# A graph network's kernel: every step's due time replaced, zero products ahead of the last post products, an earlier table load for the last sigmoids, token weights first on ScalarE's queue

## The chip, the cores and the metric

The kernel runs on one core of a Trainium2 chip. The metric is the device time of one execution in microseconds (us). Engines: PE (TensorE), DVE (VectorE), ACT (ScalarE), POOL (GpSimd) and SP (SyncE, which only issues transfers).

## The reference

32 graphs of 256 nodes with 64 features, and a symmetric 0/1 adjacency. Two layers, each added to its input and normalised over the features:

```python
# layer 0, per node n over its neighbours m (adj > 0)
h_mod = concat(x[n], x[m]) @ W_pre + b_pre
m = concat(mean, max, min, std of h_mod over the neighbours)
m_all = concat(m, m * log(deg + 1) / 4.86, m * 4.86 / log(deg + 1))
x = layernorm(x + concat(x, m_all) @ W_post + b_post)
# layer 1
m = relu(relu(x @ W1 + b1) @ W2 + b2)
msg = relu(adj @ m)
gi, gh = msg @ W_ih.T + b_ih, x @ W_hh.T + b_hh
r, z = sigmoid(gi_r + gh_r), sigmoid(gi_z + gh_z)
n = tanh(gi_n + r * gh_n)
x = layernorm(x + (1 - z) * n + z * x)
```

## The kernel before

The 32 graphs go in 16 pairs; in a pair the graphs are b = 0 and 1. All that a pair needs is cut into steps, named (name, b, t). Maximum and minimum over the neighbours are taken with tables: the nodes are cut into groups of five, and for each group DVE builds the maximum over every subset of its five nodes in four doublings (TABLE b.1 to b.4, L1064). PE turns the tables (TP b.t, L645), 13 tiles for a graph. Products with the adjacency (M b.t, L657) and a relu on ACT (L890) make one-hot columns of which subset each node has, and PE selects (SELECT d, L666): a burst of 16 products makes two slots of main_ps. Of the 13 slots of a graph the first is copied to `ext` by ACT (FIRST b, L898 by its helper L841), the others are folded in by DVE with a maximum over 128x1024 (FOLD b.i, L1052, 24 per pair). Then `ext` is halved twice (EXT b.0 and b.1, L1072, L1078).

main_ps holds three slots, so a burst waits until the slots that it writes over are folded. The rest of PE's products (all but SELECT) go in turn to two banks of pool_ps, each of which ACT empties: step k waits for step k - 2 to be emptied. Those steps are V (node values, L633, L635), SQ (sums over the neighbours, L616), MST (the mean and the deviation turned, L625), U (the post products, L704 to L706), HT (h turned, L713), M1, M2, MSG (the second layer, L725, L736, L750), GA and GB (its gates, L767), and W_TURN, W_GRU and W_SUM (weights, once).

POOL computes the statistics (STAT), narrows the adjacency to bf16 (NARROW), adds up the biases (BIAS, once, L1251 to L1263) and does the elementwise parts of both layers (AMP, ATT, YPART, YH, ROOTH, H, M2R, RH, NARG, MINUS, PLUS, ZPART, YO, ROOTO, OUT); in the last pair those of `LATE` are DVE's. ACT has STD (a root), LOG, SQH and SQO (squares) and NEW (a tanh) besides. DVE has VARH, CENTRE and VARO (sums over features), JOIN and CENTRE_W (weights, once).

The order on each engine is fixed by tables written out in the code (L70 to L144): each step has three due times, for the middle, the first and the last pair, `in_order` adds 40 for each pair and sorts. Each engine runs its own sorted list in order; semaphores hold the steps to their data. One layer's steps of a pair are spread over several pairs of time, so the list of a middle pair holds steps of up to four pairs before it.

Ahead of the first pair PE runs 11 zero products (L605) and then waits for `first_in`, 64 from four transfers: `wc_pm` from SP (L528) and the three parts of `w_tok` from ACT (L1033 to L1035), the first of which follows a wait for one memset. In the last pair it runs zero products ahead of HT (30), M1 (2), M2 (2), MSG (7) and GB (2), L798.

Of the kernel before, what the change touches and what calls it, by code (L numbers as in the profile page):

```python
# [1366 lines left out]
```

## Time and profile before

| | us |
|---|---|
| median of 3 runs | 662.48 (660.83 to 664.8) |
| the profiled execution | 660.98 |
| its span, first to last instruction | 659.2 |
| PE busy | 599.4 (91%) |
| DVE busy | 595.9 (90%) |
| ACT busy | 484.7 (74%) |
| POOL busy | 371.2 (56%) |
| folds on DVE (L1052), 384 of 1.223 | 469.5 |
| table loads of the roots on ACT (L854), 30 of 1.283 | 38.5 |

The span is in 40 slices; the busy shares of all of them:

```profile
PE   7888999999999999999999999999999999998782
DVE  4999999999999999999999999999999999998933
PEclk8999999999999999999999999999999999999987
```

A digit is the busy share of a slice in tenths; PEclk is TensorE's granted clock, in tenths of full speed. The first slice and the last three differ from the rest. A wait in brackets in the rows below is the idle time of the engine just before an instruction, with what released it.

### The profile page before, as it was taken

The page shows a single profiled execution, that of the slowest core. Times are in us where ns is not written, and L with a number is a line of the kernel's source. Part 1 is how long each engine was busy: PE and PEld are TensorE (multiplying, and loading weights), DVE is VectorE, ACT ScalarE, POOL GpSimd, SP SyncE. Part 2 cuts the span into 40 slices and gives each one's busy share as a digit, 9 for nine tenths or more (in the row PEclk, how much of TensorE's full clock was granted, in tenths as well). Part 3 has the DMA queues.
Part 4 walks back from the last instruction along what each step waited for, and adds up shares of the span by engine and source line. Part 5 has one row for each costly group of instructions (what it writes and reads, how often), then busy time and mean ns, then how long its engine had stood idle before and what let it go on. Part 6 is the DMA issues. An engine that isn't in the chain of part 4 may idle for free.

```text
span 659.2 us, 16419 instructions
## 1 busy us (share of the span) xinstructions
PE 599.4 (91%) x5723; PEld 413.3 (63%) x5725; DVE 595.9 (90%) x696; ACT 484.7 (74%) x981; POOL 371.2 (56%) x671
## 2 busy tenths in 40 slices
PE   7888999999999999999999999999999999998782
...
DVE  4999999999999999999999999999999999998933
...
PEclk8999999999999999999999999999999999999987
...
DMA packets 22844, 14.64 MB, mean 22 GB/s; under 512 B 12266, under 2 KB 22636, under 8 KB 22764
## 3 DMA queue, kind: packets, MB, share of 16 engines
...
q14 instruction: 32, 0.26, 0.1%
...
## 4 chain that ended last, share of the span: by engine, by line
PE 63%; DVE 18%; issue 9%; POOL 6%; ACT 4%; POOLq 0%; DVEq 0%; ACTq 0%
PE main_ps L666 27%; DVE ext L1052 14%; PE pool_ps L657 6%; PE pool_ps L767 4%; PE pool_ps L645 4%; PE pool_ps L704 3%; PE pool_ps L706 3%; PE pool_ps L705 3%; PE main_ps L605 2%; PE pool_ps L633 2%; PE pool_ps L635 2%; PE pool_ps L750 2%; PE pool_ps L616 2%; DVE ext_h L1072 1%; PE pool_ps L725 1%
## 5 line engine op out<-in xcount | busy, mean ns | idle before, releaser
L1052 DVE TENSOR_TENSOR ext<-main_ps,ext 128x1024 f32<-128x1024 f32 x384 | 469.5, 1223 | 32.9 <-PE main_ps L666 18.3
L666 PE MATMUL main_ps<-onehot,tab_t 32*128 32x256 f32 x3328 | 243.8, 403 | 24.4 <-DVE ext L1052 20.3
L666 PEld LDWEIGHTS main_ps<-onehot,tab_t 32*128 32x128 f32 x3328 | 149.5, 184 | 85.3 <-DVE ext L1052 56.3
L890 ACT ACTIVATE onehot<-pool_ps,mbias 128x512 f32<-128x512 f32 (+1 forms) x224 | 144.3, 653 | 34.5 <-PE pool_ps L657 32.7
L657 PE MATMUL pool_ps<-adjt_all,match 128*128 128x256 bf16 x448 | 85.5, 277 | 10.7 <-ACT u_p L906 6.0
L841 ACT ACTIVATE tab_t<-pool_ps 128x512 f32<-128x512 f32 (+1 forms) x128 | 64.2, 513 | 29.3 <-PE pool_ps L645 27.7
L1064 DVE TENSOR_TENSOR table<-table,c_val 128x104 f32<-128x104 f32 (+3 forms) x128 | 76.7, 600 | 4.9 <-ACT c_val L841 4.6
L645 PE MATMUL pool_ps<-ident,table 128*128 128x128 f32 x416 | 71.5, 286 | 3.6 <-DVE table L1064 1.3
L657 PEld LDWEIGHTS pool_ps<-adjt_all,match 128*128 128x128 bf16 x448 | 31.3, 97 | 59.2 <-ACT onehot L890 15.2
L645 PEld LDWEIGHTS pool_ps<-ident,table 128*128 128x128 f32 x416 | 47.1, 141 | 27.0 <-ACT onehot L890 8.9
L489 POOL TENSOR_TENSOR r_h<-n_parts,rz 128x256 f32<-128x256 f32 x15 | 10.9, 726 | 79.4 <-ACT n_parts L937 79.4
L841 ACT ACTIVATE ext<-main_ps 128x1024 f32<-128x1024 f32 x32 | 32.8, 1025 | 9.7 <-PE main_ps L666 9.7
L767 PE MATMUL pool_ps<-w_gru,mh 128*128 128x256 f32 x128 | 38.0, 393 | 1.1 <-ACT mh L928 0.9
L854 ACT ACT_TABLE_LOAD x30 | 38.5, 1283 | 0.5
L616 PE MATMUL pool_ps<-c_sq,adj_f 128*128 128x129 f32 x256 | 36.2, 285 | 0.3 <-ACT tab_t L841 0.2
L1268 POOL TENSOR_TENSOR adjt_all<-adj_f,zero 128x512 bf16<-128x512 f32 x32 | 33.2, 1038 | 4.7 <-DVE wc_pm L1205 4.7
L704 PE MATMUL pool_ps<-w_ext,ext_r 128*128 128x192 f32 x128 | 33.8, 346 | 2.3 <-DVE ext_r L1078 2.1
L616 PEld LDWEIGHTS pool_ps<-c_sq,adj_f 128*128 128x128 f32 x256 | 31.8, 195 | 5.7 <-issue 3.6
L1275 POOL TENSOR_SCALAR log_c<-log_deg 128x4 f32<-128x4 f32 x16 | 3.8, 235 | 51.2 <-ACT log_deg L945 51.2
L906 ACT ACTIVATE u_p<-pool_ps 128x384 f32<-128x384 f32 x32 | 15.7, 490 | 22.1 <-PE pool_ps L706 21.5
L705 PE MATMUL pool_ps<-w_ms,ms_t 128*128 128x192 f32 x128 | 31.9, 332 | 0.0
L706 PE MATMUL pool_ps<-w_x,x_t 65*128 65x192 f32 x128 | 31.9, 330 | 0.0
...
## 6 DMA issues: line engine op xcount, KB each, us to landing
...
```

What stands on the lines that cost most here:

```text
L616: i = pe.matmul(pool_ps[:, c + nh * N:c + nh * N + 2 * D + 1], adj_fp[:, half, r], c_sq[b][:, half, :], start=(half == 0), stop=(half == H ...
L645: i = pe.transpose(pool_ps[:, c + (t - t0) * P:c + (t - t0 + 1) * P], table[b][:, GT * t:GT * (t + 1), :].rearrange("p g c -> p (g c)"), i ...
L657: last = pe.matmul(pool_ps[:, c + (t % 2) * N:c + (t % 2 + 1) * N], match[:, i, :], adj_of(q, b)[:, half, :], start=(n == 0), stop=(n == l ...
L666: return pe.matmul(main_ps[:, at:at + N], tab_t[b][rows, i * P:(i + 1) * P], onehot[i // 2][rows, t * N:(t + 1) * N], start=True, stop=True)
L704: pe.matmul(o, ext_r[:, r], w_ext[:], start=True, stop=False)
L705: pe.matmul(o, ms_t[b][:, r], w_ms[:], start=False, stop=False)
L706: i = pe.matmul(o, of_pair(x_t, q, b)[:, r], w_x[:], start=False, stop=True)
L767: pe.matmul(o, mh[:, b * N + nh * P:b * N + (nh + 1) * P], w_gru[b][:], start=True, stop=False)
L841: return act.activation(o, i, ACT.Copy)
L890: act.activation(onehot[d][:, 0:n], pool_ps[:, c:c + n], ACT.Relu, bias=mbias[:]).then_inc(emptied, 1)
L1052: dve.tensor_tensor(ext[b][:], main_ps[:, c:c + 2 * BANK], ext[b][:], ALU.max).then_inc(folded, 1)
L1064: dve.tensor_tensor(table[b][:, :, n:2 * n], table[b][:, :, 0:n], v, ALU.max).then_inc(tabled, 1)
```

## The change

Four things. All due times are replaced, so that the order of steps on every engine is another. The zero products of the last pair are keyed by name and graph, eight are added ahead of U 1, they write to bank 4 of main_ps instead of bank 0, and they wait for all folds but the last two. A sigmoid of one column stands ahead of GA's waits in the last pair. ACT's three transfers of `w_tok` start without a wait, the bias row last, and `wc_pm` has a semaphore of its own, on which DVE waits alone.

The orders that the tables give, in a middle pair (a prime is the next pair, a minus the one before, two minuses the one before that):

```
PE before  S0 M0.5 GA-- S1 GB-- M1.0 S2 U1- TP0.2 S3 TP1.0 SQ1 M1.2 S4 MST0 TP1.1 TP0.3 S5 TP1.3 V0' M1.1
           S6 SQ0' M1.3 S7 TP1.2 M0.0' S8 HT- V1' M1- S9 M1.4 U0 MST1 M0.2' M1.5 S10 M1.6 M2- TP0.0' S11 ...
PE after   S0 M0.5 GA-- S1 GB-- M1.0 S2 TP0.2 U1- M1.2 S3 SQ1 TP1.0 S4 MST0 TP0.3 TP1.3 M1.1 S5 TP1.1 V0'
           S6 SQ0' M1.3 S7 MST1 TP1.2 M0.0' S8 HT- V1' M1- S9 M1.4 U0 M0.2' M1.5 S10 M1.6 M2- TP0.0' S11 ...
DVE before F0.1 F0.2 EXT1.1- F0.3 F0.4 T1.4 F0.5 VARO F0.6 ... F0.11 T0.1' F0.12 VARH EXT0.0 CENTRE0 F1.1 ...
DVE after  F0.1 EXT1.1- F0.2 T1.3 F0.3 F0.4 T1.4 F0.5 ... F0.10 VARO F0.11 VARH T0.1' F0.12 EXT0.0 CENTRE0 F1.1 ...
ACT before ... V0' SQH M1.1 FIRST1 SQ0' M1.3 STD1 TP1.2 M0.0' ... GA GB STD0 M1.0 SQO U1 TP0.2 ...
ACT after  ... V0' STD1 FIRST1 SQ0' M1.3 MST1 TP1.2 M0.0' ... GA GB SQO M1.0 TP0.2 U1 M1.2 STD0 SQ1 ...
```

At the start:

```
PE before  V0 W_TURN M0.0 M0.2 TP0.0 V1 S0 M0.1 SQ0 TP0.3 S1 TP0.1 M0.3 M0.6 M0.4 M0.5 S2
PE after   W_TURN V0 V1 M0.0 M0.5 TP0.0 M0.2 S0 M0.1 SQ0 TP0.1 S1 TP0.2 M0.4 S2
DVE before T0.1 T0.2 T0.3 T0.4 JOIN T1.1 F0.1 T1.2 F0.2 F0.3 T1.3 F0.4
DVE after  T0.1 T0.2 T0.3 T0.4 T1.1 T1.2 JOIN F0.1 F0.2 F0.3 F0.4 T1.3
```

In the last pair:

```
PE before  S0 U1- M0.6 S1 TP0.3 M1.0 SQ1 M0.3 S2 TP1.0 TP0.2 S3 ... S8 GA- GB- S9 M1.6 S10 S11 MST1 S12 U0 U1
PE after   S0 TP0.2 U1- S1 MST0 M0.2 S2 M0.3 SQ1 M0.6 S3 ... S9 M1.5 GA- S10 GB- S11 MST1 S12 U0 U1
DVE before F0.11 CENTRE1 F0.12 F1.1 EXT0.0 F1.2 EXT0.1 ... AMP ATT YPART YH VARH H VARO
DVE after  CENTRE0 F0.11 CENTRE1 F0.12 EXT0.0 F1.1 F1.2 ... AMP ATT YPART VARO YH CENTRE0 VARH CENTRE1 H
POOL before ... YH- STAT1.0 PLUS MINUS ROOTH- H- ... RATT ROOTO OUT ZPART YO ROOTH
POOL after  ... YH- NARG MINUS ROOTH- PLUS ROOTO H- OUT STAT1.0 ... ZPART YO RATT ROOTO OUT ROOTH
```

The rest of the diff, with the first and some of the changed due times:

```diff
-IDLE_BEFORE = {'HT': 30, 'M1': 2, 'M2': 2, 'MSG': 7, 'GB': 2}
+IDLE_BEFORE = {("U", 1): 8, ("HT", 0): 30, ("M1", 0): 2, ("M2", 0): 2, ("MSG", 0): 7, ("GB", 0): 2}
...
-    ("W_GRU", 0, 0): (-535.67, -502.50, -455.73), ("W_TURN", 0, 0): (-535.37, -572.87, -544.92),
-    ("V", 0, 0): (-530.51, -594.46, -529.96), ("SQ", 0, 0): (-526.95, -539.52, -525.94), ("M", 0, 0): (-524.05, -556.48, -524.92),
...
+    ("W_TURN", 0, 0): (-614.65, -714.01, -618.58), ("V", 0, 0): (-536.77, -605.36, -538.33),
...
+        values_in = sem("values_in")
...
-        FIRST, WEIGHTS, GRU, LAYERS = 4 * 16, 7 * 16, 6 * 16, 6 * 16
+        FIRST, WEIGHTS, GRU, LAYERS = 3 * 16, 7 * 16, 6 * 16, 6 * 16
...
-            sp.dma_start(wc_pm[0:D, 0:D], w_pre[D:2 * D, :]).then_inc(first_in, 16)
+            sp.dma_start(wc_pm[0:D, 0:D], w_pre[D:2 * D, :]).then_inc(values_in, 16)
...
-                    pe.matmul(main_ps[:, 0:BANK], idle[:, 0:P], idle[:], start=True, stop=True)
+                    pe.matmul(main_ps[:, 4 * BANK:5 * BANK], idle[:, 0:P], idle[:], start=True, stop=True)
...
-                    if q.j == NPAIR - 1 and name in IDLE_BEFORE:
-                        idle_products(IDLE_BEFORE[name])
+                    if q.j == NPAIR - 1 and (name, b) in IDLE_BEFORE:
+                        pe.wait_ge(folded, folds_before(2 * SLOTS * NPAIR - 2))
+                        idle_products(IDLE_BEFORE[name, b])
...
             def gates_out(q, k, c, t0):
+                if q.j == NPAIR - 1 and t0 == 0:
+
+                    act.activation(blank[:, 1:2], blank[:, 0:1], ACT.Sigmoid)
...
-            act.wait_ge(v_pre, 1)
-            act.dma_start(w_tok[D:D + 1, D:2 * D], row(b_pre)).then_inc(first_in, 16)
             act.dma_start(w_tok[0:D, 0:D], w_pre[D:2 * D, :]).then_inc(first_in, 16)
             act.dma_start(w_tok[0:D, D:2 * D], w_pre[0:D, :]).then_inc(first_in, 16)
+            act.dma_start(w_tok[D:D + 1, D:2 * D], row(b_pre)).then_inc(first_in, 16)
+            act.wait_ge(v_pre, 1)
             copy(blank[:, 1:2], blank[:, 0:1])
...
-            dve.wait_ge(first_in, FIRST)
+            dve.wait_ge(values_in, 16)
```

## Rows read from the trace of the kernel before

**Rows 1.** The page's first part: busy time of each engine, share, instructions

```profile
PE 599.4 (91%) x5723; PEld 413.3 (63%) x5725; DVE 595.9 (90%) x696; ACT 484.7 (74%) x981; POOL 371.2 (56%) x671
```

**Rows 2.** Timeline of DVE, a middle pair (start, us, engine, line, operation, [idle before])

```profile
409.93 5.05 DVE L1052 TENSOR_TENSOR ext<-main_ps,ext 128x1024 f32<-128x1024 f32 x4 [0.32 <-PE main_ps L666]
...
415.45 1.22 DVE L1052 TENSOR_TENSOR ext<-main_ps,ext 128x1024 f32<-128x1024 f32 x1 [0.29 <-PE main_ps L666]
416.59 0.41 DVE L1084 TENSOR_REDUCE stats_h<-squares_h 128x4 f32<-128x256 f32 x1
416.91 0.68 DVE L1072 TENSOR_TENSOR ext_h<-ext 128x512 f32<-128x512 f32 x1
...
418.01 2.48 DVE L1052 TENSOR_TENSOR ext<-main_ps,ext 128x1024 f32<-128x1024 f32 x2
...
428.21 5.06 DVE L1052 TENSOR_TENSOR ext<-main_ps,ext 128x1024 f32<-128x1024 f32 x4 [0.20 <-PE main_ps L666]
433.42 2.48 DVE L1052 TENSOR_TENSOR ext<-main_ps,ext 128x1024 f32<-128x1024 f32 x2 [0.15 <-PE main_ps L666]
...
447.68 5.05 DVE L1052 TENSOR_TENSOR ext<-main_ps,ext 128x1024 f32<-128x1024 f32 x4 [0.32 <-PE main_ps L666]
```

**Rows 3.** Timeline of the start, all engines, and a doubling in the middle

```profile
5.96 1.20 PE L633 MATMUL pool_ps<-x_t,wc_pm 65*128 65x256 f32 x2
...
8.00 0.11 PEld L774 LDWEIGHTS pool_ps<-ident,w_tok 65*64 65x64 f32 x1 [0.58 <-DMA ident<-in_ident]
...
15.63 1.02 ACT L841 ACTIVATE ext<-main_ps 128x1024 f32<-128x1024 f32 x1 [1.05 <-PE main_ps L666]
...
17.78 0.81 POOL L1263 TENSOR_TENSOR b_row<-b_res,zero 1x384 bf16<-1x384 f32 x1
17.82 2.00 DVE L1064 TENSOR_TENSOR table<-table,c_val 128x208 f32<-128x208 f32 x1
...
383.91 0.36 DVE L1064 TENSOR_TENSOR table<-table,c_val 128x208 f32<-128x208 f32 x1
```

**Rows 4.** Timeline of PE, a middle pair: MST 1, M 0.2', SELECT 7

```profile
387.85 0.44 PE L625 MATMUL pool_ps<-ident,m_s 128*128 128x128 f32 x2
388.55 0.67 PE L657 MATMUL pool_ps<-adjt_all,match 128*128 128x256 bf16 x4 [0.26 <-ACT u_p L906]
...
416.73 1.15 PE L666 MATMUL main_ps<-onehot,tab_t 32*128 32x256 f32 x16
```

**Rows 5.** Timeline of DVE, the last pair's folds

```profile
596.15 3.79 DVE L1052 TENSOR_TENSOR ext<-main_ps,ext 128x1024 f32<-128x1024 f32 x3 [0.64 <-PE main_ps L666]
...
610.02 1.22 DVE L1052 TENSOR_TENSOR ext<-main_ps,ext 128x1024 f32<-128x1024 f32 x1 [1.34 <-PE main_ps L666]
```

**Rows 6.** Windows: stretch, busy time by engine (instructions), PEclk, DMA share, GB/s

```profile
629.00:630.00 1.00, 1.00 (x5) 1.00 (x4) 0.00 (x0) 0.42 (x1) 0.72 (x1) 0.50 0.06 16
```

**Rows 7.** Timeline of the end, all engines

```profile
622.96 3.73 DVE L1052 TENSOR_TENSOR ext<-main_ps,ext 128x1024 f32<-128x1024 f32 x3
...
623.85 0.59 PE L704 MATMUL pool_ps<-w_ext,ext_r 128*128 128x192 f32 x2
...
625.58 0.49 PE L706 MATMUL pool_ps<-w_x,x_t 65*128 65x192 f32 x2
...
628.17 0.89 PE L704 MATMUL pool_ps<-w_ext,ext_r 128*128 128x192 f32 x2 [2.09 <-DVE ext_r L1078]
...
632.09 6.42 PE L605 MATMUL main_ps<-idle 128*128 128x512 bf16 x29
...
637.17 0.43 DVE L465 TENSOR_TENSOR h<-y_h,stats_h 128x256 f32<-128x256 f32 x1 [1.74 <-POOL stats_h L1285]
...
646.40 1.28 ACT L936 ACT_TABLE_LOAD   x1 [1.20 <-PE pool_ps L768]
...
647.54 0.27 PE L768 MATMUL pool_ps<-b_parts,ones_p 128*128 128x256 bf16 x1
...
648.50 0.41 ACT L937 ACTIVATE n_parts<-pool_ps 128x256 f32<-128x256 f32 x1
```

More of the change, by code:

```diff
@@ L96 @@
+    ("SELECT", 0, 6): (-494.71, -498.23, -485.15), ("SELECT", 0, 7): (-493.17, -496.70, -479.97),
+    ("SELECT", 0, 8): (-490.57, -488.04, -477.09), ("SELECT", 0, 9): (-484.73, -486.49, -473.72),
+    ("SELECT", 0, 10): (-480.42, -483.20, -469.48), ("SELECT", 0, 11): (-476.73, -478.67, -466.13),
+    ("SELECT", 0, 12): (-473.79, -473.74, -429.07),
 }
 ACT_STEPS = {
-    ("FIRST", 0, 0): (-507.78, -546.03, -504.35), ("STD", 0, 0): (-503.86, -525.02, -512.62),
-    ("FIRST", 1, 0): (-488.27, -493.90, -472.17), ("STD", 1, 0): (-485.37, -478.82, -452.14),
@@ L121 @@
-    ("FOLD", 1, 12): (-469.41, -470.54, -453.13), ("EXT", 1, 0): (-469.12, -468.19, -452.48),
-    ("EXT", 1, 1): (-467.03, -467.57, -448.48), ("VARH", 0, 0): (-451.86, -449.80, -430.43),
-    ("JOIN", 0, 0): (-442.34, -536.06, -494.10), ("CENTRE", 0, 0): (-366.37, -367.32, -349.86),
-    ("CENTRE", 0, 1): (-361.60, -360.93, -342.78), ("VARO", 0, 0): (-343.64, -341.23, -297.41),
+    ("CENTRE_W", 0, 0): (-644.00, -504.64, -378.65), ("TABLE", 0, 1): (-538.25, -693.36, -537.50),
+    ("TABLE", 0, 2): (-528.23, -573.77, -529.76), ("TABLE", 0, 3): (-524.67, -571.73, -528.16),
@@ new lines @@
+    ("FOLD", 0, 8): (-503.25, -519.21, -495.09), ("FOLD", 0, 9): (-502.39, -517.36, -493.63),
+    ("FOLD", 0, 10): (-501.47, -513.96, -493.31), ("FOLD", 0, 11): (-500.21, -511.90, -492.45),
+    ("FOLD", 0, 12): (-496.07, -510.73, -484.88), ("EXT", 0, 0): (-495.54, -499.49, -484.20),
+    ("FOLD", 1, 1): (-492.51, -503.02, -483.57), ("FOLD", 1, 2): (-492.03, -499.37, -479.13),
+    ("FOLD", 1, 3): (-490.16, -499.30, -478.40), ("EXT", 0, 1): (-489.13, -499.19, -473.10),
+    ("FOLD", 1, 4): (-483.26, -499.09, -478.23), ("FOLD", 1, 5): (-481.61, -494.50, -477.19),
@@ new lines @@
+    ("FOLD", 1, 6): (-481.57, -485.55, -473.83), ("FOLD", 1, 7): (-481.33, -483.05, -473.49),
+    ("FOLD", 1, 8): (-480.48, -481.30, -470.25), ("FOLD", 1, 9): (-479.50, -479.99, -463.69),
+    ("FOLD", 1, 10): (-478.51, -479.88, -460.44), ("FOLD", 1, 11): (-477.91, -477.24, -459.39),
+    ("FOLD", 1, 12): (-477.16, -476.27, -458.13), ("EXT", 1, 0): (-474.83, -472.19, -457.59),
+    ("EXT", 1, 1): (-471.34, -469.96, -457.33), ("VARH", 0, 0): (-459.79, -456.84, -411.11),
+    ("JOIN", 0, 0): (-451.39, -549.01, -418.89), ("CENTRE", 0, 0): (-373.04, -373.65, -260.18),
@@ L125 @@
+    ("CENTRE", 0, 1): (-366.78, -372.02, -237.05), ("VARO", 0, 0): (-341.11, -367.63, -219.72),
 }
 GPSIMD_STEPS = {
-    ("BIAS", 0, 0): (-617.54, -594.83, -616.15), ("NARROW", 0, 0): (-572.78, -602.09, -568.03),
-    ("NARROW", 1, 0): (-551.52, -569.92, -553.12), ("STAT", 0, 0): (-508.20, -550.29, -511.80),
-    ("STAT", 0, 1): (-502.99, -513.05, -506.98), ("STAT", 1, 0): (-494.39, -496.19, -487.83),
-    ("STAT", 1, 1): (-484.31, -485.27, -468.57), ("RATT", 0, 0): (-474.03, -477.64, -440.33),
@@ L131 @@
-    ("AMP", 0, 0): (-462.01, -460.14, -437.87), ("YPART", 0, 0): (-461.47, -457.13, -434.47),
[4 rows of a table removed]
-    ("PLUS", 0, 0): (-403.44, -419.73, -363.51), ("MINUS", 0, 0): (-402.35, -420.64, -366.83),
-    ("ZPART", 0, 0): (-391.98, -414.12, -357.63), ("YO", 0, 0): (-385.85, -391.48, -353.08),
-    ("ROOTO", 0, 0): (-316.88, -337.52, -244.06), ("OUT", 0, 0): (-315.30, -316.62, -196.15),
+    ("BIAS", 0, 0): (-672.43, -659.84, -693.21), ("NARROW", 0, 0): (-563.95, -659.87, -562.99),
+    ("NARROW", 1, 0): (-559.99, -609.47, -558.64), ("STAT", 0, 0): (-512.38, -563.96, -521.05),
```

51 lines of the change are left out of this document (22 added, 29 removed), and 39 rows, old and new, of tables (GPSIMD_STEPS, POOL_STEPS).

## The prediction

> **What bounds the kernel now.** I read the page first: DVE and PE are both busy nine tenths of the span, in nearly every slice [rows 1], so no engine total decides and the waits do. Then the timelines of DVE and PE over one steady pair. A fold (the maximum over 1024 columns, `fold`) takes 1.22 us; there are 24 per pair. The fold at 409.93 comes back at 447.68: a pair lasts 37.75 us. In it DVE waits for PE four times, 0.32 + 0.29 + 0.20 + 0.15 = 0.96 us [rows 2]; everywhere else the next fold is there and PE waits. So DVE bounds the middle, and all that an order can give there is 0.96 us a pair, less what it turns into new waits. The ends remain: the head up to the first fold, the last pair's folds, and a serial chain of about 31 us after the last fold.
>
> The order of an engine is its table sorted by due time; what follows compares the sequence before with the one after, engine by engine. Names are those of the tables; SELECT d is the d-th burst of 16 selecting products, FOLD b.i the i-th fold of graph b, a prime the next pair.
>
> **Head.** PE's first step becomes W_TURN instead of V 0. W_TURN needs `ident`, which is fifth on SyncE's queue; PE's weight load for it waited for that transfer until 8.00, while V 0 started at 5.96 [rows 3]. PE is in order, so V 0 slips to about 8.25: +2.3 us. The earlier token weights and the separate `values_in` give nothing: V 0 starts just as the 11 idle products end, and these stay. What is late next: V 0 feeds four TABLE steps, TP 0, SELECT 0 and FIRST. V 1 now lies in the shadow of the TABLE steps and no longer ahead of SELECT 0, which takes back about 1 us; but `onehots` of M 0.1 (0.7 us and PE's product ahead of it) goes ahead of `first_slot` on ScalarE: FIRST from 15.63 to about 17.2, FOLD 0.1 +1.6 us. Against it, TABLE 1.2 stood behind FOLD 0.1 and took 2.00 us, where the same form takes 0.36 in the middle; FOLD 0.2 came only behind its end, at 19.8 [rows 3]. It now runs ahead of FOLD 0.1, in DVE's idle time. FOLD 0.2 is then bound by FOLD 0.1, 17.2 + 1.03 + 1.24 = 19.5: -0.3 us. JOIN (three short operations) also moves into the idle time. If TensorE has the higher clock when SELECT 0 runs, it is -1.7; if V 0 runs at the lower one and nothing is taken back, +2. I take -0.3, by the nearer reading.
>
> GpSimd writes its rows of biases (17.78) while TABLE 1.2 takes 2.00 us [rows 3]. The Trainium skill (SBUF — State Buffer, its terms) says that VectorE and GpSimd hold a shared port pair for a whole instruction and the loser fully blocks. By that rule the 2.00 us would come back wherever TABLE 1.2 meets BIAS; in idle time it costs nothing, and the sum is the same by both.
>
> **Middle.** PE: MST 1 leaves the place behind U 0 (SELECT 9 to 10, the heaviest stretch) for the stretch behind SELECT 7, where PE has room. MST 1's transposes start at 387.85, and the next step starts at 388.55 after a wait for `u_p` [rows 4]; with the step gone, M 0.2' runs at once and only M 1.5 waits for `u_p`. I get 0.30 us per pair for SELECT 10, 11, 12, 0 to 4, which lie back to back on PE; so the waits of 0.20 and 0.15 go and FOLD 0.8 comes 0.30 earlier. The other moved steps (TP 0.2 and M 1.2, TP 1.0 and SQ 1) stay within the same stretch up to SELECT 4: zero.
>
> DVE: VARO moves from behind FOLD 0.5 to behind FOLD 0.10, and VARH ahead of FOLD 0.12. A reduction takes 0.32 us of the engine (416.59 to 416.91 [rows 2]). Both now fall between FOLD 0.8 and 0.12, where only 0.29 us was idle, so FOLD 0.12 comes 2 x 0.32 - 0.29 = 0.35, with rounding of gaps 0.4 us later counted from FOLD 0.8. Behind it is a fixed gap: SELECT 7 writes over the slot that FOLD 0.12 reads, so it waits for it (416.73 after the end at 416.67), and FOLD 1.1 waits for SELECT 7: 1.27 us at least. Before, VARH, EXT and CENTRE filled 1.34 us of it (418.01 - 416.67); now EXT and CENTRE fill 1.0 and DVE waits. Gain there 0.07, so FOLD 1.1 is 0.32 later counted from FOLD 0.8. Together: -0.30 + 0.32 = about 0 per pair. What MST 1 gave is given back at SELECT 7. Bounds: all of MST 1 kept, -0.30 x 14 = -4.2 us; on the other side +0.4 a pair, +5.6.
>
> ScalarE's order: STD 1 (a table load of 1.28, as in [rows 7], and 0.4 for the root) goes ahead of FIRST 1. FIRST 1 then ends about 1.0 us later, some 0.5 us before FOLD 1.1 wants it. The cover is SELECT 7's gap. SQ 0' and M 1.3 are queued behind STD 1 as well, and TP 1.2 and M 0' on PE wait for them; they end about when SELECT 8 is due (room below 0.1 us). GpSimd: STAT 1.0 goes behind YH and NARG (0.7 each), still over a microsecond before STD 1 reads it; H goes behind ROOTO, and HT keeps about 0.5 us. SyncE's loads of x for pair j now stand behind the adjacency of pair j + 1, whose wait is for SQ 0 of pair j - 1; x is still there half a pair ahead of V: zero. Likewise the partly exchanged NARROWs.
>
> **Last folds.** In the last pair the gap of SELECT 7 was nearly empty: FOLD 1.1 started at 610.02 after a wait of 1.34 [rows 5]. EXT 0.0 now stands in it instead of behind FOLD 1.1: -0.6 (its 0.68 at the engine's spacing). PE between SELECT 0 and 2 loses SQ 1, TP 0.3 and two M and gets TP 0.2 and MST 0, about 1 us less, so the wait of 0.64 at 596.15 goes [rows 5]; SELECT 1 comes 0.1 later than DVE wants it. H of the pair before no longer stands behind STAT 1.0 on GpSimd; I count nothing for it. Sum -1.15, taken as -1.2; between -3 (all waits there) and +1.5 (a new wait like the largest).
>
> **After the last fold.** U 0's products run from 623.85 to 626.07, 2.2 us; U 1's from 628.17 to about 632.05, 3.9 us: the granted clock is 0.50 in that stretch, the level of 1.2 GHz, after TensorE had stood idle from 626.1 to 628.1 [rows 6, 7]. Now eight zero products run in that gap. Thirty take 6.42 us, so eight take 1.7: from 626.07 to 627.8, ahead of U 1's start, and they delay nothing. The new wait on `folded` is for fold 382 of 384, the first of the last three, over by 622.96 + 3.73 / 3 = 624.2 [rows 7]; behind it on PE are only those products and U 1. U 1 at the full level takes 2.05: -1.85. If the clock falls nevertheless, 0; if the products overrun, up to +0.5.
>
> The chain to h counts from U 1: u_p, AMP to YH, squares, variance, root, h at 637.17 to 637.60, while the 30 products ahead of HT ended at 638.51. So the products, not h, set HT, with 0.9 us to spare. The new order puts VARO, ROOTO and OUT of pair 13 ahead of the last ROOTH, about 0.7 us on GpSimd: hidden by that spare time. HT moves with U 1's end.
>
> The sigmoids' table was loaded at 646.40 for 1.28 us, behind the products of GA. Now the load runs behind `message_out`, about 644.95 to 646.4 with its one-column sigmoid. But GB's products end only at 647.81 (647.54 + 0.27), so `n_parts` of GB can end at 648.6 instead of 648.91 [rows 7]: -0.3, not -1.28. PE is late next. The Trainium skill (ScalarE: Activation LUTs, What ACT_TABLE_LOAD costs) puts a switch at 1283 ns of load plus about 1380 ns of drain. The first figure is the row's; of a drain the trace shows none, the sigmoid follows the load at once. With a drain the estimate would still be bound by GB, as before.
>
> **Sum.** Head -0.3, middle 0, last folds -1.2, post products -1.85, table -0.3: -3.7 us. The profiled execution took 660.98 (span 659.2); the median of the three runs is 662.48. 662.48 - 3.7 = 658.8; the range 660.83 to 664.8 of the runs before is as wide as the effect. I take 658.7.
>
> **Rivals.**
> 1. The middle keeps what MST 1 gives, because DVE's gaps close better than by my count. For: DVE then waits for PE only once per pair. Against: SELECT 7's fixed gap. 14 x -0.30: 654.5. Chance 0.22.
> 2. The head is not taken back: W_TURN holds PE and the clock is low for V 0 and SELECT 0; +2 instead of -0.3: 661.0. Chance 0.15.
> 3. Slower: ScalarE becomes the bound at SELECT 8. STD 1's 1.7 us ahead of FIRST 1 and SQ 0' is covered by 0.5 and below 0.1 us; it decides once the root reaches ScalarE over 0.5 us late, or SQ 0' out is later than SELECT 7. At 0.6 us a pair it is +8.4: 667.1. Against: GpSimd has idle time ahead of it. Chance 0.13.
> 4. The zero products don't hold the clock: 660.6. Chance 0.10.
> My forecast has 0.40, its own range 657 to 660.5.
>
> Faster by over 0.5% (3.3 us, about what a measurement can tell from no change) is below 659.2: two thirds of my case and all of rival 1, 0.49. Slower is rival 3 for the most part and a tail of 2, 0.13. Within: 0.38. The range takes in rival 1 and the others but most of 3: 653.0 to 664.0.
>
> **What would show it.** First fold near 18.3 and second near 19.5; W_TURN the first product after the idle ones. A pair of 37.7 to 37.8 us with a wait of about 0.25 ahead of FOLD 1.1 and none at FOLD 0.12 (rival 1: 37.4; rival 3: 38.2 and more, with FIRST or SQ out ended late). The clock at 1.00 over U 1, and U 1 in 2 us. The table load ahead of GA's products, GB's `n_parts` 0.8 us after GB's last product. Wrong would be a middle that differs by over 0.1 us a pair either way.

## The result, and the profile after

The kernel after takes 652.03 us (median of 4 runs, 651.2 to 653.99); the kernel before, on the same chip, 661.7. The ratio is 0.9853, with an interval of 0.9822 to 0.9884: 9.7 us faster, where 3.7 was forecast, and below the low end of the range. The profiled span went from 659.2 to 650.5 us, 8.7 less.

Where they went can be read fold by fold: both kernels run the same 384 folds in the same order, so the k-th fold of one timeline of DVE stands against the k-th of the other (in a row of n folds they are spaced evenly).

| point | before | after | gained so far | since the point above | forecast |
|---|---|---|---|---|---|
| FOLD 0.12, first pair | 34.22 | 34.24 | 0.0 | 0.0 | -0.3 |
| FOLD 1.7, third pair | 125.04 | 122.99 | 2.05 | -2.05 | no term |
| FOLD 1.7, fifteenth pair | 579.29 | 574.58 | 4.71 | -2.66 | 0 |
| last fold | 625.47 | 618.23 | 7.24 | -2.53 | -1.2 |
| end of the span | 659.2 | 650.5 | 8.7 | -1.46 | -2.15 |

Each line is one execution of each kernel. The first came out near its term, but it isn't the same in every execution of after (see v0_filled and point 7 below); every other line missed its own. The rows that answer to those of before:

The page's first part, and DVE and TensorE's clock over 40 slices, of the kernel after [rows 1]:

```profile
PE 598.6 (92%) x5733; PEld 410.2 (63%) x5733; DVE 588.4 (90%) x696; ACT 478.4 (74%) x979; POOL 376.8 (58%) x671
DVE  4899999999999999999999999999999999999943
PEclk7999999999999999999999999999999999999997
```

The timeline of DVE in a middle pair of the kernel after [rows 2]:

```profile
413.07 0.69 DVE L1079 TENSOR_TENSOR ext_h<-ext 128x512 f32<-128x512 f32 x1
413.68 0.41 DVE L1096 TENSOR_REDUCE stats_o<-y_o 128x4 f32<-128x256 f32 x1
414.30 3.79 DVE L1059 TENSOR_TENSOR ext<-main_ps,ext 128x1024 f32<-128x1024 f32 x3 [0.21 <-PE main_ps L669]
...
424.23 7.69 DVE L1059 TENSOR_TENSOR ext<-main_ps,ext 128x1024 f32<-128x1024 f32 x6 [0.23 <-PE main_ps L669]
...
441.06 3.83 DVE L1059 TENSOR_TENSOR ext<-main_ps,ext 128x1024 f32<-128x1024 f32 x3 [0.36 <-PE main_ps L669]
...
461.81 5.05 DVE L1059 TENSOR_TENSOR ext<-main_ps,ext 128x1024 f32<-128x1024 f32 x4 [0.23 <-PE main_ps L669]
```

The wait ahead of FOLD 1.1 (0.21) and none at FOLD 0.12 are as foretold; DVE still waits nearly 1 us a pair, also at FOLD 1.7 and 1.11 (0.23 and 0.15), where the prediction had the waits go. Yet FOLD 1.7 comes back from 424.23 to 461.81: 37.58 us, not 37.75.

The timeline of the start of the kernel after [rows 3]:

```profile
7.02 0.22 PE L777 MATMUL pool_ps<-ident,w_tok 65*64 65x65 f32 x1 [1.83 <-DMA ident<-in_ident]
7.07 0.77 PE L636 MATMUL pool_ps<-x_t,wc_pm 65*128 65x256 f32 x2
...
17.27 1.02 ACT L845 ACTIVATE ext<-main_ps 128x1024 f32<-128x1024 f32 x1
...
18.32 1.23 DVE L1059 TENSOR_TENSOR ext<-main_ps,ext 128x1024 f32<-128x1024 f32 x1 [5.43 <-ACT ext L845]
19.73 2.48 DVE L1059 TENSOR_TENSOR ext<-main_ps,ext 128x1024 f32<-128x1024 f32 x2 [0.18 <-PE main_ps L669]
```

PE in the middle, and DVE in the last pair, of the kernel after [rows 4, 5]: MST 1 now stands behind SELECT 7, and FOLD 1.1 of the last pair (603.61) waits 0.54 us instead of 1.34, with EXT 0.0 in the gap ahead of it.

```profile
414.19 0.44 PE L628 MATMUL pool_ps<-ident,m_s 128*128 128x128 f32 x2
...
603.61 5.05 DVE L1059 TENSOR_TENSOR ext<-main_ps,ext 128x1024 f32<-128x1024 f32 x4 [0.54 <-PE main_ps L669]
608.96 3.79 DVE L1059 TENSOR_TENSOR ext<-main_ps,ext 128x1024 f32<-128x1024 f32 x3 [0.31 <-PE main_ps L669]
```

A window of the kernel after (columns as in [rows 6]), and the timeline of its end [rows 7]: the clock is 1.00 over U 1, and no table load stands ahead of the one-column sigmoid.

```profile
621.00:622.00 1.00, 0.71 (x4) 0.75 (x5) 0.87 (x3) 0.00 (x0) 0.72 (x1) 1.00 0.18 44
```

```profile
618.66 1.89 PE L608 MATMUL main_ps<-idle 128*128 128x512 bf16 x8
...
620.35 0.79 DVE L1085 TENSOR_TENSOR ext_r<-ext_h 128x256 f32<-128x256 f32 x1
621.28 0.56 PE L707 MATMUL pool_ps<-w_ext,ext_r 128*128 128x192 f32 x2 [0.73 <-DVE ext_r L1085]
...
636.53 0.19 ACT L937 ACTIVATE blank<-blank 128x1 f32<-128x1 f32 x1
...
640.89 0.43 DVE L498 TENSOR_TENSOR n_arg<-n_parts,r_h 128x256 f32<-128x256 f32 x1
...
641.72 0.42 ACT L965 ACTIVATE n_new<-n_arg 128x256 f32<-128x256 f32 x1 [1.40 <-DVE n_arg L498]
```

### The profile page after: what moved, and what is told of

It is laid out like the page before. It is cut to its first block, busy times and chain, and to the rows that moved or that the text cites. A ratio compares the mean times of both kernels' runs of the same rounds, so it can differ in the third digit from the quotient of the medians.

```text
span 650.5 us, 16435 instructions
## 1 busy us (share of the span) xinstructions
PE 598.6 (92%) x5733; PEld 410.2 (63%) x5733; DVE 588.4 (90%) x696; ACT 478.4 (74%) x979; POOL 376.8 (58%) x671
## 4 chain that ended last, share of the span: by engine, by line
PE 70%; ACT 11%; issue 8%; DVE 8%; DMA 1%; POOL 0%; SPq 0%; POOLq 0%; ACTq 0%; DVEq 0%
PE main_ps L669 28%; DVE ext L1059 7%; PE pool_ps L660 7%; PE pool_ps L648 6%; PE pool_ps L770 5%; PE pool_ps L619 4%; PE pool_ps L707 3%; PE pool_ps L709 3%; PE pool_ps L708 3%; ACT onehot L894 2%; ACT L965 2%; PE pool_ps L753 1%; PE pool_ps L638 1%; PE pool_ps L636 1%; PE pool_ps L728 1%
## 5 line engine op out<-in xcount | busy, mean ns | idle before, releaser
L660 PE MATMUL pool_ps<-adjt_all,match 128*128 128x256 bf16 x448 | 87.8, 278 | 11.3 <-ACT u_p L910 5.8
L845 ACT ACTIVATE tab_t<-pool_ps 128x512 f32<-128x512 f32 (+1 forms) x128 | 65.8, 514 | 28.5 <-PE pool_ps L648 27.4
L1071 DVE TENSOR_TENSOR table<-table,c_val 128x104 f32<-128x104 f32 (+3 forms) x128 | 71.7, 561 | 5.2 <-ACT c_val L845 4.9
L660 PEld LDWEIGHTS pool_ps<-adjt_all,match 128*128 128x128 bf16 x448 | 32.9, 97 | 60.3 <-ACT onehot L894 25.5
L1282 POOL TENSOR_SCALAR log_c<-log_deg 128x4 f32<-128x4 f32 x16 | 7.1, 446 | 56.8 <-ACT log_deg L952 56.7
L707 PE MATMUL pool_ps<-w_ext,ext_r 128*128 128x192 f32 x128 | 31.7, 329 | 0.7 <-DVE ext_r L1085 0.7
```

The source lines that it names most:

```text
L660: last = pe.matmul(pool_ps[:, c + (t % 2) * N:c + (t % 2 + 1) * N], match[:, i, :], adj_of(q, b)[:, half, :], start=(n == 0), stop=(n == l ...
L707: pe.matmul(o, ext_r[:, r], w_ext[:], start=True, stop=False)
L845: return act.activation(o, i, ACT.Copy)
L1071: dve.tensor_tensor(table[b][:, :, n:2 * n], table[b][:, :, 0:n], v, ALU.max).then_inc(tabled, 1)
```

## The experiments

Times below are medians; ratios are to the kernel before in runs on the same chip. The one-column sigmoid, the transfers or the eight products can be taken alone; the order can't be split by changing single due times at will, as PE and ScalarE then wait for each other. So several kernels keep both tables and cut the run in three stretches by the old due times:

```diff
     def place(n, j):
-        middle, first_, last_ = steps[n]
-        return SPAN * j + (first_ if j == 0 else last_ if j == NPAIR - 1 else middle)
+        t = [SPAN * j + steps[n][k + (1 if j == 0 else 2 if j == NPAIR - 1 else 0)] for k in (0, 3)]
+        part = (t[0] >= CUTS[0]) + (t[0] >= CUTS[1])
+        return part, t[TAKE[part] == "A"]
...
+CUTS, TAKE = (-410.0, 75.0), "ABB"
```

### The parts, one at a time

**start_order** (`TAKE` "ABB"):

> The kernel before, with the order of after up to the end of about the second pair of graphs, and the order of before from there on (cut at a due time of -410 by the old tables, about 105 us of real time). Ledger theory: fold by fold, after stood 2.05 us ahead at fold 1.6 of the third pair and nothing ahead at fold 0.12 of the first; the gain belongs to the order of the second and third pair, -0.9 by the end of the second pair and about -2.0 by the end of the third. As the cut lies at the third pair, -0.9 to -1.5 us. The prediction's step (only the head matters, -0.3): within -0.3. Chance theory: the fold at 125.04 came 0.85 us late by an event of that one execution and not by the order; then fold 0.7 of the third pair is -0.9 and what lies behind is the same as in before.

659.7 us, ratio 0.998 (0.996 to 0.9999). Ahead by 0.63 us at the first fold of the third pair, 1.0 at FOLD 1.7 of the third pair, 1.43 at FOLD 1.7 of the last. The gain is the order's and not an event of one execution: from FOLD 0.12 of the first pair to FOLD 1.7 of the third it takes 90.8 us in before and in seven more profiles with the old start (90.3 to 92.1 in the other three), and 88.7 to 88.8 in all eight profiles with the whole new order. The trace of the kernel before shows where PE stood still there, in its timeline:

```profile
114.06 0.66 PE L645 MATMUL pool_ps<-ident,table 128*128 128x128 f32 x4 [0.24 <-ACT sums L847]
...
115.23 1.15 PE L666 MATMUL main_ps<-onehot,tab_t 32*128 32x256 f32 x16 [0.20 <-DVE ext L1052]
116.83 0.44 PE L713 MATMUL pool_ps<-ident,h 128*128 128x128 f32 x2 [0.46 <-ACT tab_t L841]
```

0.90 us of waits, two of them for ScalarE; in the same stretch after has one of 0.18, for DVE. The prediction had looked at this stretch of neither order.

**middle_order** (`TAKE` "BAB"):

> The kernel before, with the order of after only between the third and the fifteenth pair of graphs (cuts at due times of -410 and 75). Spacing theory: a fold that follows a fold starts 1.28 us after it, one that another operation follows gives the engine over after 1.14 us; after has 14 and not 16 fold-to-fold steps in a pair, so a pair takes 37.60 and not 37.75 us, and twelve pairs give -1.8 us. Prediction's step: what MST 1 gives is given back at SELECT 7, 0 us, pair 37.75. Rival 1 of the prediction: pair 37.4, -4.2 us.

659.7 us, ratio 0.9978 (0.9963 to 0.9994). A pair takes 37.60 us (FOLD 1.7 at 426.42 and 464.03); 2.23 us ahead at the end of the stretch, 0.35 lost at the hand-over to the old order (the pair there takes 38.19, in before 37.84). The size of the pair is that of the spacing theory, but see gap_moves_new.

**end_order** (`TAKE` "BBA"):

> The kernel before, with the order of after only from the last pair's folds on (cut at a due time of 75, about 580 us), no zero products ahead of U 1. Ledger theory: the folds behind 579 us give -2.5 us (the waits of 0.39, 0.57, 0.64, 0.40 and 1.34 us on DVE become 0.45, 0.34, 0.54 and 0.31), nothing after the last fold: -2.5 us. Prediction's step: -1.2 us.

659.45 us, ratio 0.9979 (0.9953 to 1.0004). The last fold at 623.97: 1.5 us earlier than before, where after gains 2.5 in the same stretch. The interval leaves no gain just possible. The three parts give 1.43 + 1.90 + 1.67 = 5.0 us at FOLD 1.7 of the last pair; the whole order gives 7.4. Most of the 2.4 us between them is lost where the two orders meet: from FOLD 1.7 of the fifteenth pair to the last fold end_order takes 43.62 us, as after does (43.64; before 46.18), but the pair ahead of that, at the cut, takes 38.76 instead of 37.84, which is 0.92; middle_order loses its 0.35 there; and at the first cut start_order's pair takes 38.10, after's 37.43. These three are 1.9 us. So a stretch of the new order needs the new order beside it.

**order_alone** (all due times, nothing else):

> The kernel before with all due times of after and nothing else: no zero products ahead of U 1, no early sigmoid, token weights as before. Ledger theory: last fold 7.2 us earlier, as in after, since none of the three other parts lies ahead of it; after the last fold as in before: -7.2 us, 654.2. By the prediction: order alone -1.5, the eight products -1.85, the table -0.3. Rival: the eight products and the early load are worth 1.5 us only with the new order; then order alone is -7.2 +- 0.5.

653.67 us beside 661.18, ratio 0.9881 (0.9864 to 0.9898): -7.5 us. The order carries about four fifths of the change.

**eight_products** (the diff's zero products and their wait, in the kernel before):

> The kernel before with one part of the change: eight zero products ahead of U 1, into bank 4 and behind the wait for the folds. Clock theory: they hold the granted clock at 1.00, U 1 takes 2.05 instead of 3.9 us, the whole -1.85 us, and the folds are as before. Rival: the clock falls all the same, 0 us; or they overrun the halving of ext, up to +0.5.

661.76 us, ratio 1.0008 (0.999 to 1.0026): nothing. Its windows show why:

```profile
618.00:620.00 2.00, 0.71 (x16) 0.30 (x8) 1.92 (x2) 1.97 (x4) 0.34 (x1) 1.00 0.00 0
620.00:622.00 2.00, 1.87 (x16) 1.24 (x16) 1.30 (x2) 1.56 (x2) 1.92 (x4) 0.55 0.00 0
...
624.00:626.00 2.00, 2.00 (x17) 1.20 (x14) 1.18 (x2) 0.00 (x0) 1.75 (x3) 0.50 0.00 0
...
628.00:630.00 2.00, 1.94 (x11) 1.10 (x11) 1.75 (x4) 0.49 (x1) 0.00 (x0) 1.00 0.00 0
```

U 1 ran at the full clock, but the clock was at 0.50 from about 620.2 to 627, over the last two bursts: the last fold came 1.6 us later, about what U 1 gained. Ahead of that fall PE had waited 1.20 and 1.42 us for folds. The fall isn't the work of the zero products: PE has the same two waits in before, where the clock fell only at 628, and dve_spread (below), which has no such products, shows the fall at 620 in its windows, with U 1 at the full clock as well:

```profile
620.00:622.00 2.00, 1.75 (x16) 1.22 (x16) 1.42 (x2) 1.68 (x2) 1.92 (x4) 0.56 0.00 0
```

With the old order of the end the clock falls at the one place or the other, and the products fill only the second.

**after_without_eight** and **end_and_eight** (the products out of after; and into end_order):

> The kernel after without the eight zero products ahead of U 1. Clock theory of the prediction: U 1 runs at 1.2 GHz again, +1.85 us against after. Second theory: where the clock falls at the end differs from one execution to the next; with the order alone it fell at 620 in the profile and hit the last folds; on the median the eight products are then worth about 0.5 to 1 us. Third: 0.

> The kernel before with the order of after from the last pair on (the run end_order, 659.45 us) and the eight zero products. Clock theory: the new order keeps PE busier between 605 and 622 (waits of 0.61, 0.43 and 0.71 us instead of 1.20, 1.42 and 0.81), so the gap ahead of U 1 is the only one in which the clock falls, and the eight products fill it: 2 us below end_order, 657.3. Rival, the eight never do more than 0.5 on the median: 659.

654.28 us, ratio 0.988 (0.986 to 0.99), 2.2 above after; and 658.33, ratio 0.9954 (0.9933 to 0.9974), 1.1 below end_order, half of what was expected, and the two intervals overlap. With the new order of the end, PE's waits ahead of the last folds in after are these, where before had 1.20, 1.42 and 0.81:

```profile
614.38 0.44 PE L628 MATMUL pool_ps<-ident,m_s 128*128 128x128 f32 x2 [0.43 <-ACT n_parts L944]
615.53 1.15 PE L669 MATMUL main_ps<-onehot,tab_t 32*128 32x256 f32 x16 [0.71 <-DVE ext L1059]
```

In end_and_eight the clock stays at 1.00 until 649; in after_without_eight it is at 0.50 from 620 to 626, over U 1. So the products pay, 2.2 us in after, where the order has closed the gaps ahead of them; in the old order they gave nothing.

### Why a middle pair is 0.15 us shorter

**dve_spread** (three entries of DVE in the middle stretch):

```diff
-    ("TABLE", 1, 3): (-509.04, ...
-    ("EXT", 1, 1): (-467.03, ...
-    ("CENTRE", 0, 1): (-361.60, ...
+    ("TABLE", 1, 3): (-507.00, ...
+    ("EXT", 1, 1): (-468.50, ...
+    ("CENTRE", 0, 1): (-352.00, ...
```

> The kernel before; only DVE's order between the third and the fifteenth pair is changed, and only so that fewer folds follow each other: EXT 1.1 goes between FOLD 0.1 and 0.2, TABLE 1.3 between FOLD 0.2 and 0.3, CENTRE 0.1 between FOLD 1.4 and 1.5. Spacing theory (a fold behind a fold costs 1.28 us, a fold with another operation behind it 1.14): two fold-to-fold steps fewer in a pair, pair 37.75 - 0.28 = 37.47, twelve pairs -3.4 us. Rival, PE paces the pair and DVE's waits for PE take up whatever DVE saves: pair 37.75, 0 us, the waits of 0.32, 0.20 and 0.15 us grow by 0.28 together.

662.15 us, ratio 1.0021 (0.9997 to 1.0045); the pair is 37.75 us. Two rows of its timeline of DVE:

```profile
427.99 0.41 DVE L1134 TENSOR_TENSOR table<-table,c_val 128x104 f32<-128x104 f32 x1
...
437.26 1.23 DVE L1122 TENSOR_TENSOR ext<-main_ps,ext 128x1024 f32<-128x1024 f32 x1 [0.24 <-ACT ext L911]
```

The folds took 0.28 us less of a pair, but TABLE 1.1 took 0.41 instead of 0.26, FOLD 0.1 had a new wait of 0.24 for ScalarE, and DVE's waits are 0.97 in sum, in before 0.96. They did not grow by 0.28, as the rival had it. So this run alone doesn't decide what paces the pair; gap_moves_new below does, where a pair is as short as in after with DVE's order untouched. DVE's order isn't what makes it short. The chain of waits in the middle pair runs over PE for the most part; its line, before:

```profile
by line: PE main_ps L666 36.8%; DVE ext L1052 9.9%; PE pool_ps L657 8.2%; issue 5.1%; PE pool_ps L767 5.1%; PE pool_ps L645 4.9%; PE pool_ps L704 4.0%; PE pool_ps L706 3.5%; PE pool_ps L705 3.4%; PE pool_ps L616 2.4%; PE pool_ps L635 2.3%; 
```

**dve_of_after**, **mst1_alone** and **mst1_with_std1** (DVE's order; MST 1 at -483.95; MST 1 at -485.00 with STD 1 at -488.40):

> The kernel before; between the third and the fifteenth pair DVE alone has nearly the order of after (EXT 1.1 and TABLE 1.3 as in the run above, TABLE 0.4' behind FOLD 1.4, VARO behind FOLD 0.10, VARH ahead of TABLE 0.1'), PE, ScalarE and GpSimd keep that of before. Spacing theory: two fold-to-fold steps fewer (-0.28), EXT 0.0 now straight behind FOLD 0.12 (1.32 instead of 1.14, +0.18 in SELECT 7's gap): pair 37.6 to 37.7, -0.6 to -1.8 us. Prediction's step for VARO and VARH without MST 1: +0.32 a pair, +3.8 us, pair 38.07. PE rival: 0.

> The kernel before; only the step MST 1 of the middle pairs is moved, from behind U 0 to behind M 0.0' ahead of SELECT 8. Prediction's step: SELECT 10 to 12 and 0 to 4 come 0.30 us earlier, DVE's waits of 0.20 and 0.15 ahead of FOLD 1.7 and 1.11 go and nothing takes it back, as VARO and VARH stay: pair 37.45, 14 pairs -4.2 us. Rival: the stretch is not PE's alone; the fold-to-fold loop takes it back, at most -0.1 a pair.

> The kernel before; between the third and the fifteenth pair MST 1 is moved straight behind SELECT 7 on PE and ScalarE, and STD 1 ahead of FIRST 1 on ScalarE. MST 1 alone made a pair 0.56 us longer (38.31), with a wait of 1.09 us on PE ahead of it. Coupling theory: it waited for the root, which stood behind FIRST 1, SQ 0' and M 1.3 on ScalarE; with STD 1 ahead of them that wait goes and the pair is 37.75 or up to 0.15 shorter: 12 pairs, 0 to -1.8 us. Rival (the prediction's third case): FIRST 1, SQ 0' and M 1.3 now come late, PE waits for them instead, pair 38 and more, +3 us and more.

666.69 us (ratio 1.0074, 1.0051 to 1.0097), 670.79 (1.0135, 1.0108 to 1.0163) and 663.89 (1.0027, 1.0002 to 1.0051): all slower, pairs of 38.20, 38.31 and 37.97 us. Each runs into a step of another engine. Timelines of mst1_alone (PE), of dve_of_after (DVE), of mst1_with_std1 (PE):

```profile
423.82 0.44 PE L693 MATMUL pool_ps<-ident,m_s 128*128 128x128 f32 x2 [1.09 <-ACT tab_t L909]
```

```profile
429.82 0.72 DVE L1134 TENSOR_TENSOR table<-table,c_val 128x104 f32<-128x104 f32 x1
439.26 1.22 DVE L1122 TENSOR_TENSOR ext<-main_ps,ext 128x1024 f32<-128x1024 f32 x1 [0.24 <-ACT ext L911]
```

```profile
420.07 0.44 PE L695 MATMUL pool_ps<-ident,m_s 128*128 128x128 f32 x2 [0.55 <-ACT sums L917]
```

MST 1 waits for ScalarE's queue: the root it needs ends at 423.28, and the wait ends with the copy queued behind it (423.19, 0.58 us). With the root moved forward it waits for SQ 0' out. In dve_of_after TABLE 1.1, 0.26 us in before, takes 0.72 where it meets GpSimd's NARROW, in every pair of the stretch, and FOLD 0.1 waits for ScalarE as in dve_spread.

**gap_moves** and **gap_moves_new** (seven entries around SELECT 7, as in the diff; then the same seven with TP 1.1 at -492.45 instead of -492.60, so that NEW runs ahead of its copy on ScalarE):

```diff
-    ("MST", 1, 0): (-478.58, ...    ("M", 1, 1): (-489.52, ...    ("TP", 1, 1): (-494.22, ...
+    ("MST", 1, 0): (-485.00, ...    ("M", 1, 1): (-492.85, ...    ("TP", 1, 1): (-492.60, ...
-    ("STD", 1, 0): (-485.37, ...    ("SQH", 0, 0): (-450.14, ...  ("YH", 0, 0): (-452.89, ...
+    ("STD", 1, 0): (-488.60, ...    ("SQH", 0, 0): (-453.00, ...  ("YH", 0, 0): (-456.00, ...
-    ("TP", 1, 3): (-491.33, ...
+    ("TP", 1, 3): (-492.95, ...
```

> The kernel before; between the third and the fifteenth pair the steps around SELECT 7 stand as in after, all together: on PE M 1.1 ahead of SELECT 5, TP 1.1 behind it, MST 1 behind SELECT 7; on ScalarE SQH and M 1.1 ahead of V 0', STD 1 ahead of FIRST 1; on GpSimd YH ahead of STAT 1.0. DVE keeps the order of before. Group theory: ScalarE is freed of about 1.1 us (SQH 0.4, one-hot columns of M 1.1 0.7) just where STD 1 (1.7 us) goes, so FIRST 1 and SQ 0' are in time, PE's waits for SQ 0' out go, and the pair is 37.6 or less: 12 pairs, -1.8 us or more. Rival: DVE's order is needed too, pair 37.75 to 37.97.

> The kernel of gap_moves with one place changed: on ScalarE NEW stands ahead of TP 1.1's copy, as in after, and not behind it. Theory: ScalarE's serial work between SELECT 4 and SELECT 8 holds two table loads (tanh 1.28, root 1.28) and is what paces that stretch; NEW's load now falls into the 1.05 us in which ScalarE waited for TP 1.1. The copies of V 0' come at least 1 us earlier, the pair goes from 38.76 to between 37.6 and 37.75: 661 to 659.5 us. Rival: more of after's order is needed (DVE's, or NARROW 0 on GpSimd), pair 38 or more, 665 or more.

674.78 us, ratio 1.02 (1.0161 to 1.0239), pair 38.76; and 659.33, ratio 0.997 (0.9947 to 0.9993), pair 37.59, as FOLD 1.1 shows in its timeline of DVE:

```profile
416.80 2.48 DVE L1122 TENSOR_TENSOR ext<-main_ps,ext 128x1024 f32<-128x1024 f32 x2
...
454.39 2.48 DVE L1122 TENSOR_TENSOR ext<-main_ps,ext 128x1024 f32<-128x1024 f32 x2
```

The timeline of ScalarE in the one and in the other:

```profile
421.53 0.60 ACT L911 ACTIVATE tab_t<-pool_ps 128x512 f32<-128x512 f32 x1 [1.05 <-PE pool_ps L715]
422.14 1.28 ACT L1028 ACT_TABLE_LOAD   x1
423.44 0.42 ACT L1028 ACTIVATE n_new<-n_arg 128x256 f32<-128x256 f32 x1
```

```profile
410.79 1.28 ACT L1028 ACT_TABLE_LOAD   x1
412.09 0.42 ACT L1028 ACTIVATE n_new<-n_arg 128x256 f32<-128x256 f32 x1
412.41 0.58 ACT L911 ACTIVATE tab_t<-pool_ps 128x512 f32<-128x512 f32 x1
```

One place in ScalarE's queue makes 1.17 us a pair: the tanh's load falls either into its wait of 1.05 us for TP 1.1 or behind it, ahead of the copies of V 0' and the root. With it the group gives the pair of after, 37.59 beside 37.58, DVE's order left as it was. At FOLD 1.7 of the fifteenth pair that is 1.9 us of the 2.66: of the twelve pairs of before seven take 37.73 to 37.78 and five 37.84 to 38.17, of those of after ten take 37.57 to 37.62, and what makes the longer ones long isn't shown. (The Trainium skill, ScalarE: Activation LUTs, What ACT_TABLE_LOAD costs, adds about 1380 ns of drain to a load; here the tanh starts 0.02 us behind its load's end, and 1.28 is all that the rows charge.)

### The transfers, the head and the sigmoid

**after_old_transfers**, **after_v0_first**, **after_again**:

> The kernel after with the transfers and semaphores of before for the token weights. The run with the order alone stood 0.91 us ahead of after at fold 0.12 of the first pair, and kept 0.73 us of it up to the last fold; its V products ran at the full clock, after's at 0.50, where the zero products had ended about 0.5 us earlier. Theory: the earlier negation of wc_pm and transfers let PE fall idle earlier and cost 0.75 us: this run is 0.75 us faster than after. Prediction's step: nothing, 0. Rival: the clock in the head differs from one execution to the next, 0 on the median.

> The kernel after; in the first pair W_TURN is put behind V 1, so that V 0 doesn't wait for ident. Theory: V 0 starts at about 5.9 instead of 7.07 us, as in before; the tables follow, FOLD 0.1 comes 1.2 us or more earlier, and up to 1 us of it is left at the last fold. Rival: the same PE and DVE work up to fold 0.12 stays the bound (it stood at 34.2 us in both kernels though FOLD 0.1 differed by 1.64 us): 0.

> The kernel after as it is, for the spread of its times and of its clock beside the other three. Both theories: 652 us; where V 0 ran at 0.50 in the first profile (FOLD 0.1 at 18.32), it runs at the full clock in others and FOLD 0.1 stands at 17.2 to 17.7.

651.94 us (ratio 0.9848, 0.9824 to 0.9873), 651.01 (0.9836, 0.9813 to 0.9859) and 651.52 (0.9848, 0.9818 to 0.9878). The head's clock differs between executions of the very same kernel: in after's first profile it is 0.50 from about 7.5 us on, in after_again from about 10.8; the last folds are then 0.66 us apart. So the 0.73 us by which order_alone's last fold came ahead of after's were no effect of the transfers, which are worth nothing that these runs can tell. W_TURN ahead of V 0 costs 0.5 us by the medians of after_again and after_v0_first, 0.8 by their ratios; the intervals overlap.

**v0_filled** (seven more zero products in the first pair):

```diff
+IDLE_HEAD = {("M", 0, 0): 4, ("TP", 0, 0): 2, ("M", 0, 2): 1}
...
+                    if q.j == 0 and (name, b, t) in IDLE_HEAD:
+                        idle_products(IDLE_HEAD[name, b, t])
```

> The kernel after with W_TURN behind V 1 (as in after_v0_first, 651.01 us) and seven more zero products in the first pair, four ahead of M 0.0, two ahead of TP 0.0 and one ahead of M 0.2, where PE stood idle for 1.05, 0.41 and less. Clock theory: the clock stays at 1.00 up to SELECT 0 and beyond, where it was 0.50 from 9.2 to 16.8; SELECT 0 takes 1.15 instead of 2.09, SQ 0 1.06 instead of 1.61: fold 0.12 of the first pair 0.5 to 1.5 us earlier, 650. Rival: the products only delay M 0.0 and TP 0.0, up to +0.5, 651.5.

652.65 us, ratio 0.9859 (0.9831 to 0.9888): 1.6 slower than after_v0_first by the medians (their intervals overlap) and 1.1 slower than after_again on the same chip, although FOLD 0.1 came at 15.13, 2.1 us earlier than there. Its windows, and GpSimd in its timeline:

```profile
9.00:17.00 8.00, 7.19 (x67) 4.78 (x65) 4.07 (x8) 5.15 (x12) 3.94 (x7) 1.00 0.16 32
17.00:26.00 9.00, 5.09 (x52) 3.34 (x51) 8.03 (x8) 5.34 (x10) 7.84 (x15) 1.00 0.44 131
26.00:30.00 4.00, 4.00 (x29) 2.52 (x31) 1.92 (x2) 2.03 (x5) 3.75 (x8) 0.57 0.00 0
```

```profile
18.31 1.03 POOL L1344 TENSOR_TENSOR adjt_all<-adj_f,zero 128x512 bf16<-128x512 f32 x1
19.43 0.23 POOL L1295 TENSOR_SCALAR deg_m<-sums 128x2 f32<-128x2 f32 x1
21.77 1.33 POOL L1305 TENSOR_TENSOR var<-mq,m_sq 128x128 f32<-128x128 f32 x1
```

The products held the clock from 9 to 17, and then PE and ScalarE met GpSimd: the statistics start behind the biases and a NARROW at 19.43 (19.44 in after), whatever PE does; ScalarE's root waited 2.20 us for the variance, PE stood still 2.13 us ahead of 24.83, and the clock fell over the next bursts instead.

GpSimd doesn't explain why FOLD 0.12 of the first pair stands at 34.2 in both kernels. The statistics start at 19.4 to 19.9 in every profile, yet with the new start and W_TURN first FOLD 0.12 stands anywhere from 33.06 (after_without_eight) to 34.60 (start_order), 33.7 on the mean of seven profiles; with the old start it is 34.22 to 34.88, 34.4 on the mean of eleven. The new start is about 0.7 us earlier on the mean, and the 0.0 of the table is a late execution of after.

**after_no_sigmoid**:

> The kernel after without the one-column sigmoid. Trace theory: in end_and_eight, which hasn't got it, the gates' sigmoids follow with no table load either, since the new order puts the last root ahead; the stretch from the last fold to the end was 32.0 us there and 32.25 in after: this run is equal to after or up to 0.25 us faster, 651.3 to 651.8. Prediction's step: the early load gives 0.3, this run 0.3 slower.

650.98 us, ratio 0.9855 (0.9829 to 0.9881). From the last fold to the end of the span it takes 31.9 us (649.0 - 617.09), after 32.3. In the timeline NEW starts 0.12 us behind the end of n_arg, in after 0.40:

```profile
639.75 0.43 DVE L564 TENSOR_TENSOR n_arg<-n_parts,r_h 128x256 f32<-128x256 f32 x1
640.29 0.42 ACT L1028 ACTIVATE n_new<-n_arg 128x256 f32<-128x256 f32 x1 [1.10 <-DVE n_arg L564]
```

The sigmoid costs 0.3 us at NEW by the traces and gives nothing: the new order puts the last root ahead of the gates, and their table is loaded already. The ratios (0.9855; after 0.9853, after_again 0.9848) can't tell so small a difference. after without it and with W_TURN behind V 1 was not run together.

## Why the prediction was wrong

Right was the direction, the wait ahead of FOLD 1.1 and the clock over U 1; wrong the size: 3.7 us were forecast, less than half of the 9.7 measured.

1. **"So DVE bounds the middle"** is the step that failed first. I counted DVE's four waits (0.96 us) as all that an order can give, and took the rest as PE waiting. PE's own waits of over 0.15 us in that pair are 0.61 + 0.44 + 0.16 + 0.25 = 1.46 us of 37.75, no more; with the small gaps counted too PE is idle for 1.74 us of the pair and DVE for 1.76. In after PE's waits are 0.44 + 0.36, while DVE's stay at 0.95. gap_moves_new shows that moves on PE, ScalarE and GpSimd shorten the pair with DVE's order as it was. The term "0 per pair" was -0.16 x 12 and more: -2.66 us.
2. **MST 1, "-0.30 per pair", given back by VARO and VARH, "+0.32"**: MST 1 alone is +0.56 a pair, since the root and the copy behind it come late on ScalarE; DVE's order alone +0.45, with TABLE 1.1 0.46 us longer beside GpSimd. The waits of 0.20 and 0.15 that were to go are 0.23 and 0.15 in after. The sum near zero was two wrong terms. The gain is of a group whose key I passed over: NEW's table load in ScalarE's wait for TP 1.1. Of SQH and M 1.1, which move out of its way, I priced nothing.
3. **The pairs between the head and the middle had no term.** I compared the first orders up to TABLE 1.3 and the steady pair, and assumed the steady pair in between. 2.05 us lay there: 1.36 between FOLD 1.7 of the second and of the third pair (38.79 and 37.43 us), where before had the 0.90 of waits, the rest ahead of it. start_order, cut in that stretch, gave 1.0 of them.
4. **Last folds "-1.2"**: -2.53. The bubble of 1.34 at FOLD 1.1 became 0.54 as EXT 0.0 moved into it, which was sized at 0.6 and is worth 1.07 at the next fold (FOLD 1.1 to 1.2 takes 1.26 us instead of 2.33), since EXT 0.0 also took 1.27 us in before, beside GpSimd's y_o, and 0.69 in after. The waits of 0.39, 0.57, 0.64, 0.40 and 1.34 us became 0.15, 0.45, 0.34, 0.54 and 0.31, 1.55 together. With the 0.58 of EXT 0.0 that is 2.1 of 2.53; the other 0.4 aren't taken apart.
5. **U 1 "-1.85"** was right for after, but not as a part that adds: alone it is worth nothing. The fourth rival had the wrong form; the clock was held at U 1 and lost at the last folds. In after, counted from the last fold, U 1 starts 0.36 us later than in before (EXT 1.1 takes 0.79 us instead of 0.42 beside GpSimd's y_out), u_p and GB's `n_parts` are out 1.30 earlier, NEW starts 1.17 earlier, and y_o, 0.42 us long instead of 0.71, makes it -1.46 at the end.
6. **The table load "-0.3"**: right that it is worth little, wrong in its working: there is no load left to hide, and the call costs 0.3.
7. **Head "-0.3"**: 0.0 in the two profiles of the table, about -0.7 on the mean of the profiles. W_TURN did hold PE (V 0 at 7.07), the first fold was 1.6 us late, the second came at 19.73 as before. The spread of 1.5 us between executions of this start was larger than the term.

Of the rivals, the first (the middle keeps its gain, 654.5) lay nearest in time, but by another mechanism and half its size; the third (ScalarE late at SELECT 8) did occur, in mst1_with_std1 (37.97 us) and gap_moves (38.76), but not in the whole order.

Still open: the last 0.5 us by which the whole order beats its three parts, and what the pair of FOLD 0.8 at 372.08 in the kernel before waits for, 0.35 us more than in other pairs; it is in every profile of the old middle and in none of the new.
